# Expert gates applied behind the second expert product, activations on two engines, and no bias product

### What is the reference?

```python
spikes_enc = jax.nn.sigmoid(inputs_embeds @ enc_W + enc_b)
cont = flat @ s2c_W + s2c_b                       # 64 features
logits = jnp.tanh(cont @ rW1 + rb1) @ rW2 + rb2   # 8 experts
...
gates = (jax.nn.one_hot(topi, E, dtype=cont.dtype) * w[..., None]).sum(1)
h = jax.nn.relu(jnp.einsum('nm,emh->enh', cont, We1) + be1[:, None, :])
expert_out = jnp.einsum('enh,ehm->enm', h, We2) + be2[:, None, :]
output_flat = jnp.einsum('enm,ne->nm', expert_out, gates)
spikes_moe = jax.nn.sigmoid(output_flat @ c2s_W + c2s_b).reshape(b, s, H)
decoded = jax.nn.sigmoid(spikes_moe @ dec_W + dec_b)
```

### Which lines change?

The gate is no longer applied to the hidden chunks. It is applied to the result of the second product: for a pair of experts (2i, 2i+1) the four chunks are multiplied into one PSUM bank, the even expert in rows 0 to 63 and the odd one in rows 64 to 127; VectorE then adds the expert bias, multiplies with the gates and, from the second pair on, adds the result to an accumulator in SBUF. The gates are laid out for this (64 partitions per expert, 1 MB). Eviction of the chunks is bias and relu only: even chunks by VectorE, odd ones by ScalarE, into eight places instead of four. The bias product is gone. The written lists of all engines are new.

```diff
-        gb = sb("gb", [P, E, S])
+        gb = sb("gb", [P, E // 2, S])
         W = sb("W", [P, NT, NH * L])
+        hid = sb("hid", [P, 8, S])
...
+        r1g = sb("r1g", [M + E, S])
+        r1T, gT = r1g[0:M], r1g[M:M + E]
+        acc = sb("acc", [P, S])
...
+        def place(ch):
+
+            return (ch + 4) % 8
...
         ORDER = {
             "pe": order(
-                "x_exp0 x_exp1 t_y0 x_exp2 x_exp3 c_us0 x_sec0 x_sec1 t_y1 x_exp4 x_exp5 c_us1 x_exp6 x_exp7 c_int0 "
-                "c_head0 c_head1 x_sec2 x_exp8 x_exp9 c_us2 c_head2 x_sec3 x_exp10 x_exp11 c_us3 c_head3 c_head4 "
-                "c_head5 c_head6 c_head7 x_sec4 c_int1 c_head8 c_head9 c_head10 c_head11 c_head12 c_head13 c_head14 "
-                "c_head15 x_sec5 c_int2 c_head16 c_head17 c_head18 c_head19 c_head20 c_head21 c_head22 c_head23 "
-                "x_exp12 x_exp13 c_int3 c_head24 c_head25 c_head26 c_head27 c_head28 c_head29 c_head30 c_head31 h_eT "
-                "t_xnT x_exp14 x_exp15 h_proj0 f_enc0 f_enc1 h_proj1 f_enc2 f_enc3 h_proj2 f_s2c h_proj3 x_sec6 "
-                "f_route x_sec7 f_logit h_q x_c2s0 x_c2s1 x_c2s2 x_c2s3 f_gT h_gates x_dec0 h_k h_carry c_hoT h_back "
-                "x_dec1 h_ex h_sg"),
+                "x_exp0 x_exp1 t_y0 x_exp2 x_exp3 c_us0 x_exp4 x_exp5 t_y1 x_exp6 x_exp7 x_sec0 c_us1 x_exp8 x_exp9 "
+                "x_sec1 c_int0 x_exp10 x_exp11 c_us2 c_head0 c_head1 c_head2 c_head3 c_head4 c_head5 c_head6 c_head7 "
+                "x_exp12 x_exp13 c_us3 c_int1 c_head8 c_head9 c_head10 c_head11 c_head12 c_head13 c_head14 c_head15 "
+                "x_sec2 c_int2 c_head16 c_head17 c_head18 c_head19 c_head20 c_head21 c_head22 c_head23 h_eT c_int3 "
+                "c_head24 c_head25 c_head26 c_head27 c_head28 c_head29 c_head30 c_head31 t_xnT h_proj0 x_exp14 "
+                "x_exp15 h_proj1 f_enc0 f_enc1 f_enc2 f_enc3 h_proj2 f_s2c h_proj3 x_sec3 f_route f_logit h_q x_c2s0 "
+                "x_c2s1 h_gates x_c2s2 x_c2s3 h_k f_gT x_dec0 h_carry c_hoT h_back x_dec1 h_ex h_sg"),
             "dve": order(
-                "x_exp0 x_exp1 l_st x_exp2 x_exp3 c_u0 l_norm c_u1 c_p0 x_exp4 x_exp5 x_exp6 c_u2 c_u3 x_exp7 c_p1 "
-                "x_exp8 x_exp9 c_u4 c_u5 c_p2 x_exp10 l_sum x_exp11 t_y0 t_y1 c_u6 t_st c_p3 t_xn x_exp12 x_exp13 "
-                "h_eT t_xnT0 t_xnT1 h_proj0 h_proj1 c_den x_exp14 c_hm x_exp15 h_proj2 f_s2c h_st h_proj3 x_out f_top "
-                "f_gate h_fi c_norm h_q f_gT h_F h_m h_dcin x_dec0 h_G h_ex c_hoT0 c_hoT1 x_dec1"),
+                "x_exp0 l_st x_exp2 x_exp4 l_norm c_u0 c_u1 x_exp6 c_p0 x_gate0 x_exp8 c_p1 c_u2 c_u3 x_gate1 x_exp10 "
+                "c_p2 c_u4 c_u5 l_sum t_y0 t_y1 c_u6 t_st c_p3 x_exp12 t_xn h_eT t_xnT0 t_xnT1 h_proj0 x_gate2 "
+                "x_exp14 c_den h_proj1 c_hm c_norm h_proj2 f_s2c h_st x_gate3 h_proj3 x_out h_fi f_top f_gate h_q h_F "
+                "f_gT h_m h_dcin h_G h_ex x_dec0 c_hoT0 x_dec1 c_hoT1"),
             "act": order(
-                "c_exp0 c_exp1 c_exp2 c_num0 c_num1 c_exp3 c_num2 c_num3 h_eT t_xnT0 t_xnT1 f_enc0 h_proj0 h_proj1 "
-                "f_enc1 f_enc2 f_enc3 h_proj2 h_proj3 f_route x_out f_top x_c2s0 x_c2s1 x_c2s2 x_c2s3 h_gates h_qbd0 "
-                "h_og h_k h_qbd1 c_hoT0 h_qbd2 h_dec c_hoT1 h_dc h_qbd3 h_ex x_dec0 x_dec1 h_sg"),
+                "x_exp1 x_exp3 x_exp5 c_exp0 x_exp7 c_exp1 c_exp2 x_exp9 x_exp11 c_num0 c_exp3 c_num1 c_num2 h_eT "
+                "c_num3 x_exp13 t_xnT0 t_xnT1 h_proj0 h_proj1 x_exp15 f_enc0 f_enc1 f_enc2 f_enc3 h_proj2 h_proj3 "
+                "f_route x_out x_c2s0 f_top x_c2s1 h_gates x_c2s2 x_c2s3 h_og h_k h_qbd0 h_qbd1 h_qbd2 h_dc c_hoT0 "
+                "x_dec0 h_dec c_hoT1 h_ex x_dec1 h_sg h_qbd3"),
             "pool": order(
-                "l_st c_mask0 c_mask1 c_bd1 c_qd c_mask2 l_gain c_bd2 c_bd3 c_bd4 c_bd5 c_mask3 c_bd6 c_bd7 t_st h_st "
-                "c_norm g_rows h_vh h_wv"),
+                "l_st c_mask0 c_mask1 c_qd c_mask2 c_bd1 c_bd2 l_gain c_bd3 c_mask3 c_bd4 c_bd5 c_bd6 c_bd7 t_st "
+                "c_norm h_st g_rows h_vh h_wv"),
...
+                sp_.wait_ge(gated.sem, gated.at(b, 0))
                 sp_.sem_inc(passed, 1)
-                sp_.dma_start(gb[:], gs.unsqueeze(0).broadcast_to((P, E, S))).then_inc(gb_in.sem, 16)
+                for r in range(2):
+                    src = gs.rearrange("(i r) s -> r i s", r=2)[r].unsqueeze(0).broadcast_to((M, E // 2, S))
+                    sp_.dma_start(gb[r * M:(r + 1) * M], src).then_inc(gb_in.sem, 16)
...
             def x_out(b, u, half):
-                act.wait_ge(w2_t.sem, w2_t.at(b, NCH))
+                act.wait_ge(gated.sem, gated.at(b, 7))
                 act.wait_ge(c2s_t.sem, c2s_t.at(b, 0))
-                act.activation(oTh[:], Y[2][:], ACT.Copy).then_inc(oT_ok.sem, 1)
+                act.activation(oTh[:], acc[:], ACT.Copy).then_inc(oT_ok.sem, 1)
+
+            def x_exp(b, u, half, ch):
+                act.wait_ge(w1_t.sem, w1_t.at(b, ch + 1))
+                if ch < 4:
+                    act.wait_ge(w2_t.sem, max(w2_t.at(b, -4), 0))
+                elif ch < 8:
+                    act.wait_ge(dec_t.sem, dec_t.at(b, 0))
+                else:
+                    act.wait_ge(w2_t.sem, w2_t.at(b, 4 * (ch // 4) - 4))
+                act.activation(hid[:, place(ch), :], Y[ch % 2][:], ACT.Relu, bias=be1[:, ch:ch + 1]).then_inc(hida_ok.sem, 1)
...
             def f_gT(b, u, half):
                 dve.wait_ge(gT_t.sem, gT_t.at(b, 1))
-                dve.wait_ge(o_t.sem, o_t.at(b, 0))
                 dve.wait_ge(gs_in.sem, gs_in.at(b, 0))
                 dve.tensor_copy(gT[:], X[4][0:E, :]).then_inc(gT_ok.sem, 1)
 
             def x_exp(b, u, half, ch):
                 dve.wait_ge(w1_t.sem, w1_t.at(b, ch + 1))
-                dve.wait_ge(gb_in.sem, gb_in.at(b, 16))
                 if ch < 4:
+                    dve.wait_ge(w2_t.sem, max(w2_t.at(b, -4), 0))
+                elif ch < 8:
                     dve.wait_ge(dec_t.sem, dec_t.at(b, 0))
                 else:
-                    dve.wait_ge(w2_t.sem, w2_t.at(b, ch - 3))
-                dve.scalar_tensor_tensor(out=hid[:, ch % 4, :], in0=Y[ch % 2][:], scalar=be1n[:, ch:ch + 1],
-                                         in1=gb[:, ch // 2, :], op0=ALU.max, op1=ALU.mult).then_inc(hid_ok.sem, 1)
+                    dve.wait_ge(w2_t.sem, w2_t.at(b, 4 * (ch // 4) - 4))
+                dve.tensor_scalar(hid[:, place(ch), :], Y[ch % 2][:], be1[:, ch:ch + 1], 0.0, ALU.add,
+                                  ALU.max).then_inc(hidv_ok.sem, 1)
+
+            def x_gate(b, u, half, i):
+
+                dve.wait_ge(w2_t.sem, w2_t.at(b, 4 * i + 4))
+                if i == 0:
+                    dve.wait_ge(gb_in.sem, gb_in.at(b, 32))
+                    dve.wait_ge(oT_ok.sem, oT_ok.at(b, 0))
+                one = hid[:, place(4 * i), :]
+                dve.scalar_tensor_tensor(out=one if i else acc[:], in0=Y[2][:], scalar=be2p[:, i:i + 1], in1=gb[:, i, :],
+                                         op0=ALU.add, op1=ALU.mult).then_inc(gated.sem, 1)
+                if i:
+                    dve.wait_ge(gated.sem, gated.at(b, 2 * i))
+                    dve.tensor_tensor(acc[:], acc[:], one, ALU.add).then_inc(gated.sem, 1)
 
             def x_out(b, u, half):
                 dve.wait_ge(oT_ok.sem, oT_ok.at(b, 1))
-                dve.tensor_tensor(oTl[:], Y[2][:], oTh[:].bitcast(F32), ALU.subtract).then_inc(oT_ok.sem, 1)
+                dve.tensor_tensor(oTl[:], acc[:], oTh[:].bitcast(F32), ALU.subtract).then_inc(oT_ok.sem, 1)
...
                 if ch >= 2:
-                    pe.wait_ge(hid_ok.sem, hid_ok.at(b, ch - 1))
+                    done = (hidv_ok, hida_ok)[ch % 2]
+                    pe.wait_ge(done.sem, done.at(b, ch // 2))
                 w = we1[:, ch * P:(ch + 1) * P]
                 mm(Y[ch % 2][:], w, conth[:], start=True, stop=False)
                 mm(Y[ch % 2][:], w, contl[:], start=False, stop=True).then_inc(w1_t.sem, 1)
 
-            def x_sec(b, u, half, j):
-
-                if j == 0:
-                    pe.wait_ge(gT_ok.sem, gT_ok.at(b, 1))
-                    pe.wait_ge(oT_ok.sem, oT_ok.at(b, 0))
-                    mm(Y[2][0:M, :], biasout[:], gT[:], start=True, stop=False).then_inc(o_t.sem, 1)
-                pe.wait_ge(hid_ok.sem, hid_ok.at(b, 2 * j + 2))
-                for ch in (2 * j, 2 * j + 1):
-                    x = ch % 2 * M
-                    mm(Y[2][x:x + M, :], we2[:, ch, :], hid[:, ch % 4, :], start=ch == 1,
-                       stop=j == NCH // 2 - 1).then_inc(w2_t.sem, 1)
+            def x_sec(b, u, half, i):
+
+                pe.wait_ge(hidv_ok.sem, hidv_ok.at(b, 2 * i + 2))
+                pe.wait_ge(hida_ok.sem, hida_ok.at(b, 2 * i + 2))
+                pe.wait_ge(gated.sem, gated.at(b, (0, 1, 2, 4)[i]))
+                for q in range(2):
+                    for r in range(2):
```

(41 more changed lines are left out.)

3 lines of the change are left out of this document (1 added, 2 removed).

### What did one profiled run look like?

The page is one execution under the profiler, slowest core; times in us unless marked ns, Lnnn a source line. Parts: engine busy times, 40 slices in busy tenths (PEclk is TensorE's granted clock), DMA queues, the critical chain, the costliest instruction groups (busy, mean ns, idle before and its releaser), DMA issues.

```text
span 2170.1 us, 41928 instructions
## 1 busy us (share of the span) xinstructions
PE 2040.9 (94%) x14243; PEld 1372.1 (63%) x14243; DVE 1665.4 (77%) x4723; ACT 962.0 (44%) x2561; POOL 1054.3 (49%) x1166
## 2 busy tenths in 40 slices
PE   2678999999999999999999999999999999999986
PEld 1455666666666666666676666666666666676552
DVE  3347878888888888888888888888778888888754
ACT  0444454445445444454454444444444454454310
POOL 1444545545654455566545545664454566544312
PEclk8678999999999999999999999999999999999998
DMA  3112222122222211222222122222211222221201
GB/s 96 35 35 74 78 81 69 40 69 84 84 84 74 75 64 43 81 84 84 74 84 69 47 64 84 84 84 74 73 65 43 82 84 84 74 84 57 68 33 41
DMA packets 78276, 151.29 MB, mean 70 GB/s; under 512 B 11624, under 2 KB 62576, under 8 KB 73840
## 3 DMA queue, kind: packets, MB, share of 16 engines
q1 hardware_dynamic: 73968, 140.22, 20.6%
q0 software_dynamic: 4096, 8.40, 1.5%
HBM read 122.38 MB, written 26.21 MB: 68 GB/s over the span
## 4 chain that ended last, share of the span: by engine, by line
PE 74%; POOL 7%; issue 6%; ACT 4%; DVE 3%; DMA 3%; SPq 1%; POOLq 0%; DVEq 0%; ACTq 0%
PE Y L1276 9%; PE Y L1260 8%; PE X L269 6%; PE X L271 6%; PE X L270 6%; PE X L1220 5%; PE Y L1248 5%; PE X L1179 4%; PE Y L1249 4%; PE X L1196 3%; ACT hid L644 3%; PE X L1169 2%; POOL W L487 2%; POOL cbd L500 2%; PE X L1160 2%
## 5 line engine op out<-in xcount | busy, mean ns | idle before, releaser
L1001 DVE SCALAR_TENSOR_TENSOR hid<-Y,be1n,gb 128x512 f32<-128x512 f32 x512 | 368.3, 746 | 75.3 <-PE Y L1249 69.8
L601 ACT ACTIVATE W<-W,acol 128x64 f32<-128x64 f32 x1024 | 255.1, 334 | 258.8 <-POOL W L487 258.6
L453 POOL TENSOR_TENSOR rs<-vareps,mhalf 128x4 f32<-128x4 f32 x32 | 32.3, 1010 | 665.0 <-DVE vareps L759 665.0
L1260 PE MATMUL Y<-hid,we 128*64 128x512 f32 x1024 | 268.4, 613 | 2.3 <-DVE hid L1001 2.3
L1276 PE MATMUL Y<-decw,hid 128*128 128x256 f32 x1024 | 237.5, 385 | 5.0 <-ACT hid L644 1.5
L1248 PE MATMUL Y<-conth,we 128*128 128x512 f32 x512 | 233.9, 457 | 3.9 <-DVE hid L1001 2.1
L1276 PEld LDWEIGHTS Y<-decw,hid 128*128 128x128 f32 x1024 | 189.4, 190 | 38.1 <-ACT hid L644 14.2
L1249 PE MATMUL Y<-contl,we 128*128 128x512 f32 x512 | 202.4, 395 | 0.0
L500 POOL TENSOR_TENSOR cbd<-cst,blockmask 128x264 f32<-128x264 f32 x224 | 192.3, 882 | 12.2 <-PE X L1169 9.4
L1179 PEld LDWEIGHTS X<-vh,W 128*64 128x64 f32 x4096 | 151.9, 143 | 49.4 <-issue 27.9
L608 ACT ACTIVATE num<-X 128x264 f32<-128x264 f32 x128 | 49.5, 386 | 277.1 <-PE X L1179 277.1
(11 more groups left out here) (239 smaller groups left out, 4625.5 us busy)
## 6 DMA issues: line engine op xcount, KB each, us to landing
gb<-gs SPq DMA_DIRECT2D x32, 2048.0 KB, 7.2
W<-gd SPq DMA_DIRECT2D x128, 256.0 KB, 3.9
out<-z SPq DMA_DIRECT2D x32, 512.0 KB, 2.9
gdec<-dec SPq DMA_DIRECT2D x32, 256.0 KB, 3.2
decT<-gdec SPq DMA_DIRECT2D x32, 256.0 KB, 4.2
e<-in_emb,idxs POOLq DMA_INDIRECT x128, 2.6
W<-in_we SPq DMA_DIRECT2D x2, 512.0 KB
gb<-in_wall SPq DMA_DIRECT2D x1, 784.0 KB
```

The lines of the kernel that those rows point to most:

```text
L601: ins = act.activation(W[:, c, h * L:(h + 1) * L], W[:, c, h * L:(h + 1) * L], ACT.Exp, bias=acol[:, c, h:h + 1], scale=-1.0)
L1001: dve.scalar_tensor_tensor(out=hid[:, ch % 4, :], in0=Y[ch % 2][:], scalar=be1n[:, ch:ch + 1], in1=gb[:, ch // 2, :], op0=ALU.max, op1=ALU ...
L1260: mm(Y[2][x:x + M, :], we2[:, ch, :], hid[:, ch % 4, :], start=ch == 1, stop=j == NCH // 2 - 1).then_inc(w2_t.sem, 1)
```

### How long did it take before?

| what | value |
|---|---|
| median of 3 runs | 2169.64 us (2168.19 to 2171.3) |
| the profiled execution | 2171.87 us, span 2170.1 us |
| TensorE (PE) busy | 2040.9 us, 94% of the span |
| VectorE (DVE) busy | 1665.4 us, 77% |
| ScalarE (ACT) busy | 962.0 us, 44% |
| GpSimd (POOL) busy | 1054.3 us, 49% |
| chain that ended last | PE 74%, POOL 7%, issue 6%, ACT 4%, DVE 3%, DMA 3% |
| eviction of a chunk with its gate, DVE | 512 of them, 368.3 us, 746 ns each |
| second product (L1260), PE | 1024 instructions, 268.4 us |
| bias product (L1256), PE | 64 records (2 per batch), 34.1 us |
| copy of the gates to all partitions | 32 transfers of 2048 KB, 7.2 us from issue to landing |

### What happened to the run time?

Run time went up by 2.6%.

The changed kernel takes 2226.25 us (2223.43 to 2232.77) where the kernel before took 2170.47 us in the same session: a ratio of 1.0263, with a 95% interval of 1.0238 to 1.0287, or 55.8 us more. The profiled execution has a span of 2223.8 us.

What follows compares the result with a forecast made beforehand. TensorE was taken to bound the kernel; -1.0 + 0.9 + 0.15 - 0.4 = -0.35 us per batch, 11 us in all, plus a microsecond or two from preparation, gave 2157 us, range 2128 to 2188 us.

Steps and rivals of the forecast that it cites:

- attention part, without the bias product: Per batch, the bias product leaves TensorE's chain: -1.00 us; the second products stay at 1.87 us for four chunks.
- routing, in batches at full clock: Routing part of a batch: +0.9 us for the tanh, +0.15 for the last gating and addition, -0.4 given back.
- TensorE bounds the kernel: Steady state: TensorE is busy 64.07 of 65 us at full granted clock; VectorE (53.62) and ScalarE (30.22) have room.
- the bias product is 1.00 us of each batch: Bias product on TensorE: removing it takes 1.00 us of the chain from each batch, 32 us in all.
- The gates' smaller transfer: Transfer of the gates: it was not on the chain, so making it smaller gains nothing by itself.
- the tanh costs 0.9 us per batch: Between routing product and logits: no product covers the 0.68 us tanh now, so about 0.9 us per batch opens, 29 in all.
- the last gating and addition add 0.1 to 0.2 us: VectorE does them ahead of the eviction that the q product waits for: perhaps another 0.1 to 0.2 us.
- The new order and the second evicting engine: Moved h products cover waits of ScalarE evictions behind c2s, and first products wait less: some 0.3 to 0.5 us gained.
- The shorter preparation: Preparation, besides the per-batch sum: being shorter, it gives a microsecond or two.
- The strongest way to the other side: ScalarE's in-order list makes odd chunks wait behind the exponentials; TensorE loses another 1 us per batch, ending at 2190 us.

### Why was the prediction wrong?

The kernel was forecast at 2157 us (2128 to 2188) and took 2226.25 us. **The main cause: in the attention part of a batch, TensorE's own work was not what set the time, but a chain of other engines and transfers that ended just behind it. So the 1.00 us of work that was removed gained nothing there, and the new form made the chain longer: the part takes 0.99 us more per batch. The second cause: TensorE's granted clock now falls to half behind the routing in 16 of 26 batches, at 1.38 us each, 0.85 us per batch.**

The three terms, in us per batch, over 26 batches in the middle of the traces. A batch took 62.61 us before and takes 64.92 us, 2.31 us more, where 0.35 us less was forecast; the measured terms add up to this but for rounding. The attention part runs from the scan carry, a small product in the scan, to the transpose of the encoder's input; the routing is the rest.

| term | forecast | measured |
|---|---|---|
| attention part, without the bias product | -1.00 | +0.99 |
| routing, in batches at full clock | +0.65 | +0.49 |
| drops of the clock at the routing | not in the sum | +0.85 |

- **TensorE bounds the kernel, and the bias product is 1.00 us of each batch, 32 us in all.** This step failed first. With the bias product alone left out, the kernel before took 2171.5 us beside 2176.4 us with it, a ratio of 0.9984 (0.9970 to 0.9997). A chain that starts at the scan carry ended just behind TensorE's own work. It goes from the scan rows (written to DRAM), the mask rows (the same, read back to all partitions), the mask on GpSimd and the exponentials on ScalarE to the masked product on VectorE: the second state product, which needs the masked product, was at 16.57 us behind the carry with the bias product and at 16.48 us without it. In the changed kernel TensorE is idle for 49.1 us in all ahead of the second state products (6.1 us before), and each starts 0.10 us behind the end of a masked product. A TensorE busy 64.07 of 65 us, and a chain of waits that gives it 74%, did not show that. The Trainium skill, page "Trainium Kernel Development and Optimization", section "Performance Expectations", calls matmul busy time a bad metric of how close a kernel is to roofline. This case bears it out in its own way: 1.00 us less of busy TensorE gained about 0.1 us.
- **The gates' smaller transfer gains nothing by itself.** True, but the transfer was taken for harmless. It goes out 0.94 us later and takes 7.1 us where 2 MB took 7.3 us, and the scan rows behind it in the queue land 1.15 us later (7.35 us behind the carry, 6.20 us before). They feed the chain: the first mask starts 1.04 us later, and the masked product at 17.10 us behind the carry instead of 15.48. In a kernel with the waits at the routing taken out and larger pieces in the gate transfer, sending the scan rows first shortened their landing from 5.0 to 1.9 us, but delayed the mask rows by 0.85 us, and the kernel was no faster. Cutting the transfer in larger pieces alone did nothing (1.0243 of the kernel before, 1.0263 without it).
- **The granted clock stood nowhere in the sum.** Each of 17 drops to 1.2 GHz for 3.4 us began 1.1 to 2.2 us behind the logits' wait of 0.77 us for the tanh; none stood in the steady state before. From the routing product to the carry a batch with a drop takes 12.75 us and one without takes 11.37 us. The Trainium skill, page "TensorE: Matmul & The Clock Gate", section "Why this matters for your kernels", advises against idle gaps between bursts of matmuls, as they bring the slow clock back. The trace agrees in kind, but the gap here, 0.77 us in one piece, is shorter than those that the page warns of; the measurement decides.
- **Without a product in between, the tanh costs 0.9 us per batch, and the last gating and addition add 0.1 to 0.2 us.** The amount was right: at full clock the stretch from the routing product to the c2s products (those that take the experts' result back to the hidden width) takes 3.44 us, and took 3.40 us with a product of 1.01 us in it, so 1.05 us were added. (The wait for the tanh alone is 0.77 us; the forecast took the logits' old start, 1110.92, for the end of the tanh, which was at 1110.70.) The structure was wrong: the second term is not a small one on top but a path of its own beside the tanh, gating 0.75, addition 0.69, copy 0.49 us of VectorE, then ScalarE's copy and VectorE's subtraction, all between the last expert product and the c2s products. With half of the last expert products put between the routing product and the logits, the tanh's wait was gone, 1.1 us of waiting for VectorE's copy took its place, and the kernel was no faster (1.0314 of the kernel before, 1.0263 without the edit); with the gating and addition cut to 16 of 512 columns alone it was 0.5% faster; with both 1.7%, 2191.7 us beside 2168.3 us of the kernel before. That is 34 to 37 us of the 55.8 us. At the routing 1.51 us per batch came back, 0.85 us of it the price of the drops, which no longer came behind the logits; 8 drops behind the second state product's wait took their place.
- **The new order and the second evicting engine give back 0.3 to 0.5 us.** This holds where the clock stays up: from the c2s products to the carry the changed kernel takes 7.92 us for the work that took 8.42 us before. In the batches with a drop it is hidden, as they take 9.15 us. Which of the moves did it was not tried. VectorE had no less to do: an eviction takes 747 ns without the gate and 746 ns with it, and the 96 additions took 922 ns each. The shorter preparation gave more than the "microsecond or two": the stretch ahead of the 26 batches got 6.2 us shorter.

So two of the routing's amounts were right, and what failed was the term of -1.00 us, with the chain behind it, and the clock, which had no term. The strongest way to the other side was named as odd chunks that wait behind ScalarE's exponentials. That one does not appear in the changed kernel: TensorE's idle time ahead of the experts' first products is 8.2 us in all, and none of it is put down to an eviction by ScalarE. Of the 2 us that the attention part lost against its smaller work, 1.3 us are the wait of the second state product. How they split between gate transfer, the decays that now go out between the mask rows, and the order of VectorE's and GpSimd's lists stays open: the edits there moved a wait on, and none gained by more than the noise.

### What carries over to other kernels?

Before pricing work that leaves the busiest engine, look for the chain that ends just behind it: leave the work out in the old kernel and see whether the time follows, as one run of that kind would have shown here that 1.00 us of each batch was worth 0.1 us. When a step moves behind a product, price it as a path from the last product to the next one, not as load on an engine that has room on average. Waits side by side are tested together: here each of two edits alone gained at most 0.5%, both 1.7%. And when an edit opens a new wait of TensorE, read the granted clock behind it, and compare batches with a drop with batches without one: both the price of a drop and what it hides come out.

### What did the runs show that was not expected?

In the changed kernel each drop to half clock follows an idle time of TensorE of 0.77 us and the short products of the logits behind it. With the waits at the routing gone, the remaining 8 drops followed the wait of the second state product, 2.0 to 2.2 us long there, and when that was shortened to 1 us per batch on average, one was left. Not every wait is followed by a drop: in the steady state of the changed kernel 17 drops stand against some 30 waits of the logits, all 0.77 us long.

Halving the bytes of the gate transfer, in two halves of the partitions, left its duration at 7.1 us (7.3 us before). And an addition of two SBUF tiles took between 0.691 and 2.812 us; the long ones stand beside a GpSimd instruction over SBUF. VectorE, then GpSimd, same stretch of the changed kernel:

```profile
1100.47 2.81 DVE L1031 TENSOR_TENSOR acc<-acc,hid 128x512 f32<-128x512 f32 x1
```

```profile
1100.37 2.37 POOL L529 TENSOR_TENSOR z<-z,lnb 128x1024 f32<-128x1024 f32 x1
```

The addition ends 2.12 us later than at its usual 0.69 us, at 1103.28, 0.54 us behind the end of GpSimd's product (1102.74). Of the 28 additions that took over 0.75 us, 27 stand beside such a product of GpSimd, and all 28 end 0.55 us behind GpSimd's instruction. The Trainium skill, page "SBUF — State Buffer", section "Who interferes with whom", says that a VectorE instruction with two SBUF inputs and a GpSimd instruction that reads SBUF exclude each other; these rows agree.
